# Splitting the shared up weights during the experts instead of in the last stage's first batch

### What is the reference?

```python
y = jnp.einsum('ecf,efh->ech', jax.nn.silu(g) * u, w_down)      # 32 experts, 256 slots each
...
sh = jax.nn.silu(x @ sw_gate) * (x @ sw_up) @ sw_down           # shared expert, all tokens
sh = jax.nn.sigmoid(x @ w_shared_gate) * sh
out = out + sh
```

### What does the change do?

The shared up weights are split in the experts. In experts 2, 4, ... 22 ScalarE makes the high part of one piece after its other weight copies, GpSimd makes the low part, and SyncE stores the pair to wu_split, all through one input tile and one output buffer. The host gives the raw weights as 11 contiguous pieces. In the last stage's first batch the up pieces are loaded split, as in all others. The expert loop is cut in two, with one pair of experts written out between them.

```diff
+        def both(r, f):
             one_expert(r * 2 + 1, 1, 2, r + 1)
-            one_expert(r * 2 + 2, 0, 2, r + 2)
+            one_expert(r * 2 + 2, 0, 2, r + 2, *f)
+        if pieces:
+            with eng.Fori(0, NFS - 1) as r:
+                both(r, (r,))
+            both(NFS - 1, (NFS - 1,))
+        with eng.Fori(NFS if pieces else 0, E // 2 - 2) as r:
+            both(r, ())
...
# experts, sync
-        def one_expert(e, half, more, uses):
+        def one_expert(e, half, more, uses, f=None):
+            if f is not None:
+                up_piece[1](f)
             if more == 2:
                 load(e + 2, half)
             else:
                 output_early[more]()
+            if f is not None and not (isinstance(f, int) and f == NFS - 1):
+                up_piece[0](f + 1)
             sp.wait_ge(y_made, (e + 1) * NCT)
...
# experts, gpsimd: after gate_lo(e + 1) and gather(e + 2)
+            if f is not None:
+                up_piece[0](f)
...
# experts, scalar: after down_hi(e + 1)
+            if f is not None:
+                up_piece[0](f)
             keep_y(e, half, uses)
...
# last stage, sync: up_piece is (load_up, store_wu)
+        def load_up(f):
+            if not isinstance(f, int):
+                sp.wait_ge(wu_stored, f * 16)
+            sp.dma_start(up_in[:], d["sw_up_part"](f)).then_inc(piece_loaded[U], 16)
         def store_wu(f):
             sp.wait_ge(piece_lo[U], f + 1)
-            sp.dma_start(d["wu_split"][f], wu[f % 2][:].bitcast(F32)).then_inc(wu_stored[f % 2], 16)
+            sp.dma_start(d["wu_part"](f), wu[0][:].rearrange("p q k f -> p (q k f)").bitcast(F32)).then_inc(wu_stored, 16)
...
-            for which in (U, D, G):
+            for which in (D, G):
                 if 1 <= f < NFS - AT[which]:
                     load_piece(which, f + AT[which])
-            if f + 1 < NFS:
-                store_wu(f + 1)
...
             for f in range(NFS):
+                if f + 2 < NFS:
+                    load_wu(b, half, f + 2)
                 if zero(b):
                     load_first(f)
-                elif f + 2 < NFS:
-                    load_wu(b, half, f + 2)
...
# last stage, scalar and gpsimd: the up pieces' weight_hi and weight_lo leave the first batch
...
# last stage, tensor
-                if zero(b):
-                    pe.wait_ge(piece_lo[which], f + 1)
-                elif which == U:
-                    pe.wait_ge(wu_loaded[i], (r * NFS + (half * NFS + f - NFS) // 2 + 1) * 16)
+                if which == U:
+                    pe.wait_ge(wu_loaded[i], (r * NFS + (half * NFS + f) // 2 + 1) * 16)
+                elif zero(b):
+                    pe.wait_ge(piece_lo[G], f + 1)
```

More of the change, by code:

```diff
@@ L1138, in expert_stage, with experts @@
     shared.update(e_y_done=y_done, e_y_made=y_made, e_y_stored=y_stored, e_wg_lo=wg_lo, e_wu_lo=wu_lo, e_wd_lo=wd_lo)
-    def experts(eng, one_expert):
+    def experts(eng, one_expert, pieces=False):
         one_expert(0, 0, 2, 1)
-        with eng.Fori(0, E // 2 - 2) as r:
+        def both(r, f):
             one_expert(r * 2 + 1, 1, 2, r + 1)
-            one_expert(r * 2 + 2, 0, 2, r + 2)
+            one_expert(r * 2 + 2, 0, 2, r + 2, *f)
[5 more added lines that the diff above has]
+            both(r, ())
         one_expert(E - 3, 1, 2, E // 2 - 1)
@@ L1187, in read_table, with main @@
             sp.dma_start(table[:], d["table"]).then_inc(table_loaded, 16)
-        def main(*early):
+        def main(up, *early):
+            up_piece.extend(up)
             output_early.extend(early)
-            experts(sp, one_expert)
-        output_early = []
+            up_piece[0](0)
+            experts(sp, one_expert, True)
+        output_early, up_piece = [], []
         return first_weights, second_weights, read_table, main
@@ L1217, in one_expert, with main @@
                 gather(e + 2, half)
+            if f is not None:
+                up_piece[0](f)
             if not more:
                 output_early[0]()
-        def main(early):
+        def main(up, early):
+            up_piece.append(up)
             output_early.append(early)
@@ L1224, in main @@
             gather(1, 1)
-            experts(pool, one_expert)
-        output_early = []
+            experts(pool, one_expert, True)
+        output_early, up_piece = [], []
         return main
@@ L1297, in first_gate_up, with main @@
             up_hi(0, 0, 1)
-        def main(early):
+        def main(up, early):
+            up_piece.append(up)
             output_early.extend(early)
-            experts(act, one_expert)
-        output_early = []
+            experts(act, one_expert, True)
+        output_early, up_piece = [], []
         return first_gate_up, lambda: down_hi(0, 0, 1), lambda: rows_hi(0, 0), main
@@ L1459, in output_stage @@
     wu = [at(f"s_wu{i}", [P, 2, KC, P], u, F32R) for i, u in enumerate((364, 372))]
+    up_in = at("s_up_in", [P, C], 404)
     wo = [at(f"s_wo{m}", [P, 2, C], 96 + 8 * m, F32R) for m in range(KC)]
@@ L1503, in output_stage @@
     wo_loaded, wo_hi, wo_lo = sem("s_wo_loaded"), sem("s_wo_hi"), sem("s_wo_lo")
-    wu_stored = [sem(f"s_wu_stored{i}") for i in range(2)]
+    wu_stored = sem("s_wu_stored")
     wu_loaded = [sem(f"s_wu_loaded{i}") for i in range(2)]
@@ L1573, in load_piece @@
             else:
-                src = chunk(d[("sw_gate", "sw_up")[which]].rearrange("(p k) f -> p k f", k=KC), f)
+                src = chunk(d["sw_gate"].rearrange("(p k) f -> p k f", k=KC), f)
                 dst = dst.rearrange("p (k f) -> p k f", k=KC)
@@ L1585, in load_wu @@
             i = (half * NFS + f) % 2
-            if isinstance(n, int) and n == NFS:
-                for k in range(2):
-                    sp.wait_ge(wu_stored[k], (NFS + 1 - k) // 2 * 16)
+            if isinstance(n, int) and n == 0:
+                sp.wait_ge(wu_stored, NFS * 16)
             wait(sp, up_done, n - 1)
@@ L1608, in during_last_but_one @@
             sp.wait_ge(shared["gate_stored"], 16 * B)
-            for which in (G, U, D):
-                load_piece(which, 0)
+            load_piece(G, 0)
+            load_wu(0, 0, 0)
+            load_piece(D, 0)
             load_zT(0)
@@ L1624, in during_last @@
             load_first_x(1)
-            load_piece(U, 1)
+            load_wu(0, 0, 1)
             load_piece(D, 1)
@@ L1630, in during_last @@
             load_first_x(3)
-            store_wu(0)
             load_piece(G, AHEAD + 1)
-            load_piece(U, 2)
         def load_first(f):
@@ L1691, in main @@
                 sp.wait_ge(out_stored[j], 16 * B)
-        return during_last, during_last_but_one, main
+        return (load_up, store_wu), during_last, during_last_but_one, main
     def gpsimd(pool):
@@ L1743, in weight_lo @@
             else:
-                pool.tensor_tensor(wu[f % 2][:, 1], piece[:, U, :].rearrange("p (k f) -> p k f", k=KC),
-                                   wu[f % 2][:, 0].bitcast(F32), ALU.subtract).then_inc(piece_lo[U], 1)
+                pool.tensor_tensor(wu[0][:, 1], up_in[:].rearrange("p (k f) -> p k f", k=KC),
+                                   wu[0][:, 0].bitcast(F32), ALU.subtract).then_inc(piece_lo[U], 1)
         def during_last():
             pool.wait_ge(shared["e_y_done"], (E - 1) * NCT)
-            weight_lo(U, 0)
             weight_lo(D, 0)
@@ L1753, in during_last @@
             pool.memset(mhalf[:], -0.5).then_inc(setup, 1)
-            weight_lo(U, 1)
             weight_lo(D, 1)
@@ L1759, in during_last @@
             att_lo(0, 0)
-            weight_lo(U, 2)
             pool.wait_ge(c_loaded, 32)
@@ L1767, in first_work @@
                 att_lo(0, (0, 2, 4, 7).index(f))
-            if 1 <= f < NFS - AT[U]:
-                weight_lo(U, f + AT[U])
             if f == 0:
@@ L1806, in main @@
             rounds(pool, one_round)
-        return during_last, main
+        return lambda f: weight_lo(U, f), during_last, main
     def scalar(act):
@@ L1856, in weight_hi @@
             elif which == U:
[L1857 to L1860, removed]
+                dst = wu[0][:, 0]
             else:
@@ L1864, in weight_hi @@
                 dst = wd[f][:, 0, :]
-            src = staged(which, f)
+            src = up_in[:] if which == U else staged(which, f)
             if which != D:
@@ L1870, in first_weights @@
         def first_weights(f):
-            if 1 <= f < NFS - AT[U]:
-                weight_hi(U, f + AT[U])
             if f < NFS - AT[D]:
@@ L1887, in one_round @@
                     att_hi(b, ((0, 2, 4, 7) if zero(b) else (1, 4, 7, 9)).index(f))
-                if zero(b) and f == 0:
-                    weight_hi(U, 2)
                 if f in (0, 2, 4, 6) and not zero(b):
@@ L1899, in last_first @@
         def last_first():
-            for which in (G, U, D):
+            for which in (G, D):
                 weight_hi(which, 0)
@@ L1911, in last_fourth @@
         def last_fourth():
-            weight_hi(U, 1)
```

(21 more changed lines are left out.)

### What does the profiler show before the change?

The page is one execution under the profiler, slowest core; times in us unless marked ns, Lnnn a source line. Parts: engine busy times, 40 slices in busy tenths (PEclk is TensorE's granted clock), DMA queues, the critical chain, the costliest instruction groups (busy, mean ns, idle before and its releaser), DMA issues.

```text
span 1693.8 us, 26093 instructions
## 1 busy us (share of the span) xinstructions
PE 1647.0 (97%) x8512; PEld 1402.2 (83%) x8512; DVE 1272.6 (75%) x1863; ACT 697.7 (41%) x1216; POOL 836.7 (49%) x691
## 2 busy tenths in 40 slices
PE   6999999998999999999998999999999999999999
PEld 4777888876999999999986788888788888888887
DVE  7989999997756555655579687676777768687776
ACT  5746555653766666666653212121221212112121
POOL 4587777774444444444457444251433525243351
PEclk9999999999999999999999999999999999999999
DMA  4544343424766666666687655454545343433431
GB/s 156 194 155 174 125 156 141 149 100 181 253 240 244 239 241 234 228 228 230 239 278 230 234 176 162 174 182 148 179 143 178 104 155 119 155 107 114 166 99 52
DMA packets 122420, 299.06 MB, mean 177 GB/s; under 512 B 19996, under 2 KB 31260, under 8 KB 117728
## 3 DMA queue, kind: packets, MB, share of 16 engines
q1 hardware_dynamic: 103104, 263.82, 43.6%
q0 software_dynamic: 18944, 33.66, 6.9%
q10 hardware_dynamic: 288, 0.52, 0.1%
HBM read 233.34 MB, written 81.35 MB: 186 GB/s over the span
## 4 chain that ended last, share of the span: by engine, by line
PE 74%; DVE 15%; issue 6%; ACT 2%; POOL 2%; another core or an unknown queue 0%; DMA 0%; DVEq 0%; POOLq 0%; ACTq 0%; SPq 0%
PE bank L2176 25%; PE bank L1400 16%; PE bank L2190 13%; PE bank L1427 8%; PE bank L2207 5%; PE bank L1024 4%; DVE mixf L719 3%; PE bank L1392 2%; DVE bank L687 1%; DVE st L667 1%; DVE mix L726 1%; DVE zT_lo L694 1%; DVE s_wg L2027 1%; PE bank L958 1%; DVE sr L740 1%
## 5 line engine op out<-in xcount | busy, mean ns | idle before, releaser
L1024 PE MATMUL bank<-mix,w 128*128 128x512 f32 x1488 | 353.7, 394 | 12.8 <-DVE ekv L735 7.6
L1024 PEld LDWEIGHTS bank<-mix,w 128*128 128x128 f32 x1488 | 277.0, 189 | 76.3 <-DVE ekv L735 5.8
L2176 PE MATMUL bank<-s_zT,s_wu 128*128 128x512 f32 x1056 | 256.7, 392 | 9.9 <-DVE bank L1932 9.9
L2190 PE MATMUL bank<-s_wd,s_h 128*128 128x512 f32 x1056 | 254.0, 390 | 1.1 <-DVE s_h L1938 1.1
L2176 PE MATMUL bank<-s_zT,s_wg 128*128 128x512 f32 x1056 | 253.7, 389 | 0.0
L2176 PEld LDWEIGHTS bank<-s_zT,s_wu 128*128 128x128 f32 x1056 | 199.5, 189 | 53.4 <-issue 11.9
L2190 PEld LDWEIGHTS bank<-s_wd,s_h 128*128 128x128 f32 x1056 | 198.4, 188 | 42.9 <-DVE s_h L1938 1.7
L2176 PEld LDWEIGHTS bank<-s_zT,s_wg 128*128 128x128 f32 x1056 | 198.2, 188 | 41.1
L1210 POOL TENSOR_TENSOR e_wg<-e_g_in,e_wg 128x1408 fp32r<-128x1408 f32 x31 | 100.7, 3249 | 212.6 <-ACT e_wg L1234 212.6
L1707 POOL DMA_INDIRECT s_picked<-y_rows,s_slot x128 | 140.6, 1099 | 78.3 <-DVE s_total L1988 39.1
L1816 ACT ACTIVATE s_act_g<-bank 128x512 f32<-128x512 f32 x88 | 52.5, 597 | 288.6 <-PE bank L2176 282.2
(11 more groups left out here) (188 smaller groups left out, 2489.3 us busy)
## 6 DMA issues: line engine op xcount, KB each, us to landing
s_wu<-wu_split SPq DMA_DIRECT2D x77, 512.0 KB
e_g_in<-in_w_gate SPq DMA_DIRECT2D x32, 704.0 KB
e_u_in<-in_w_up SPq DMA_DIRECT2D x32, 704.0 KB
e_d_in<-in_w_down SPq DMA_DIRECT2D x32, 512.0 KB
y_rows<-e_y SPq DMA_DIRECT2D x32, 512.0 KB, 2.9
s_zT<-zT_parts SPq DMA_DIRECT2D x16, 1024.0 KB, 6.8
zT_parts<-zT_hi SPq DMA_DIRECT2D x8, 1024.0 KB
zT_parts<-zT_lo SPq DMA_DIRECT2D x8, 1024.0 KB
```

The costliest lines, as they stand in the source:

```text
L1024: last = pe.matmul(pj[m][:], w[i][:, w_part, k, m * P:(m + 1) * P], mix[:, i % 2, k, x_part, :], start=(k == 0 and q == 0), stop=(k == KC ...
L2176: last = pe.matmul(into[:], w[:, w_part, k, :], zT[:, x_part, k, :], start=(q == 0 and k == 0), stop=(q == 2 and k == KC - 1))
L2190: last = pe.matmul(yp[j][:], h[:, i, h_part, j * P:(j + 1) * P], wd[f][:, w_part, :], start=(f == 0 and q == 0), stop=(f == NFS - 1 and q ...
```

### What were the times without the change?

| what | before |
|---|---|
| median of 3 runs | 1687.3 us |
| profiled execution, its own time | 1695.61 us |
| span in the profile | 1693.8 us |
| TensorE matmul busy | 1647.0 us (97%) |
| VectorE / ScalarE / GpSimd busy | 1272.6 / 697.7 / 836.7 us |
| mean granted TensorE clock | 0.996 |
| TensorE busy, 500 to 600 us (experts) | 100.00 of 100 us |
| TensorE busy, 890 to 950 us (first batch of the last stage) | 50.07 of 60 us |
| VectorE busy, 890 to 905 us | 14.13 of 15 us |
| DMA, 845 to 860 us | share 1.00, 333 GB/s |
| ScalarE copy of one shared up piece | 0.62 us |

### What was expected?

The prediction took TensorE, which never waits in the experts (about 13.7 us each), as the bound there. It summed 1687 + 51 (late loads) - 8 (last stage's first batch) = 1730 us, range 1703 to 1764 us.

### What happened to the run time?

Run time went up by 4.0%.

The changed kernel takes 1754.28 us (median of 4 runs, 1753.06 to 1757.34) against 1687.76 us before (4 runs). The ratio is 1.0395, with a 95% interval of 1.038 to 1.0411: 66.5 us slower.

What follows compares the result with a forecast made beforehand.

Steps and rivals of the forecast that it cites:

- The loads' lateness: Experts, sync queue: weight loads go out about 14 us later, so ScalarE stands about 6 us before the next expert's SiLU.
- The slack: Experts, ahead of the down product: its first operand is ready 2.2 us early, so about 4 us reach TensorE.
- The strongest way to the other side: Loads land within 4 us, experts lose nothing, first batch returns 9.9 us: 1677 us; faster by over 0.2% had chance 0.08.
- The term that was mis-sized: Experts: about 4 us of wait reach TensorE plus 0.6 through the row copies, 4.6 us eleven times, 51 us.
- the row copies: Experts, behind the down product's wait: 0.6 us more reach TensorE through these copies.
- a dip of the clock: Experts, high end of the range only: the clock dips after each gap, 7 us a time, 1764 us.
- What the last stage gives back: Last stage's first batch: of 9.9 us TensorE loses waiting for VectorE, 8 us come back.
- The work itself: Experts: about 2.0 us of added ScalarE and GpSimd work in every second expert, which both engines could carry.
- the likeliest case: Whole kernel: the predicted time of 1730 us, with chance 0.89 of being slower by over 0.2%.
- the central term: Experts: 4.6 us lost on TensorE, eleven times, 51 us in all.

### Why was the prediction right about the cause and short on its size?

The main cause: SyncE, which runs in order, waits to store an up piece before it issues the weight loads of the expert after next, and ScalarE makes that piece only at the end of the expert. The loads go out about 14.5 us later in the expert than otherwise (16.1 us after its start instead of 1.5), and ScalarE and then TensorE wait for them in eleven experts. TensorE's clock falls from 1.00 to 0.50 in ten of these waits and just behind the first. The waits cost 47.0 us and the slower down products 24.4; the last stage gives some 8 to 10 us back, and the kernel is 66.5 us slower. With the loads put ahead of that wait, and nothing else changed, the kernel took 1679.26 us instead of 1754.28; with the loads held back in the kernel before, and no piece split in the experts, it took 1761.27 us instead of 1687.5.

- *The loads' lateness.* Forecast: the loads go out about 14 us later, the gate weight lands about 7.2 us into the next expert (619, where TensorE began that expert at 611.79), and ScalarE stands about 6 us. Measured in the changed kernel: ScalarE could copy it 7.7 us into the expert (611.84 after 604.10), after a stand of 6.95. This step held, though its landing time came from the wrong size: the 4.2 us are of 512 KB, and the gate weight has 704 KB and took 5.2 us in median. The 5.7 us that the forecast left from issue to landing were 5.3. The Trainium skill, page "DMA: Bandwidth & Descriptors", section "Anatomy of one DMA — SWDGE (gpsimd) path", states that a semaphore wait is spent on the issuing sequencer before dispatch, and that the DMA engines only work off their queues. That section tells of DMAs that GpSimd issues. The trace agrees for SyncE's: the loads were issued at 606.53, right behind the store that SyncE had waited for at 605.98.
- *The slack.* Forecast: 2.2 us of the 6 are taken up, 4.0 us reach TensorE ahead of the down product. Measured: eleven waits, 47.0 us, 4.27 each. This step held too. The strongest way to the other side was that the loads land soon enough to cost nothing. In the changed kernel they did not; with the store still ahead of the loads but the piece made early in the expert they did, and the kernel took 1679.67 us.
- *The term that was mis-sized: 4.6 us an expert, 51 in all.* The expert stage grew by 74.1 us, 6.7 an expert. The forecast had 0.6 us behind the wait, for the row copies, and put a dip of the clock only into the high end of its range. The row copies cost nothing in the changed kernel: VectorE ended them at 622.74, and the down product held TensorE until 624.74. What stood behind the wait was the clock: it fell from 1.00 to 0.50, and the down product behind the wait ran 2.2 us longer, 164.5 us for all of them instead of 140.1, 24.4 us in all. With 47.0 of waits that makes 71.4 of the 74.1. With spare products in most of the wait the clock stayed at 1.00 in ten experts, the down products took 141.7 us, and the kernel took 1740.32 us; only there did the next expert stand for the row copies, about 0.35 us each time. The Trainium skill, page "TensorE: Matmul & The Clock Gate", section "HAM oscillation — how this bites in real kernels", describes a loop in which each wait for a DMA puts the array back to its low clock, so that the cost is paid again in every step. The trace agrees, with 0.50 in the down product of eleven experts; here TensorE waits for VectorE's result behind a late load.
- *What the last stage gives back.* Forecast: 8 us. Measured: 9.7 us between the two profiles (828.3 to 818.6), of which TensorE's waits for VectorE account for 6.4 (9.9 to 3.5). Much of the rest is the clock again: before, one up product there ran at half clock behind a wait of 3.04 us and took 5.46 us instead of 2.88; the mean granted clock of the first batch was 0.97 and is 1.00 now. The old last stage varies: with the loads held back and no piece split in the experts it took 826.6 us. The whole kernel with the loads put first gained 8.2 us, so this term held. Which of the splits, stores and queue places that went away from the first batch gave it, no run took apart.
- *The work itself.* Forecast: the other engines carry the added splits. With all of them in the experts and the loads in time, the experts took 435.8 us, as before, so this held.

The sum: 1687 + 51 - 8 was forecast, +74 - 10 was measured by the stages of the two profiles. The time of 1754.28 us lies within the range of 1703 to 1764, 24 us above the likeliest case, nearly all of it the clock that the central term left out. The 6.7 us an expert are close to the 7 us with a dip of the clock that the forecast kept for its high end, so the range held by a cause that it named. Its bounds do not follow from their terms, though: with 8 us taken back, 3 us a time give 1712 and not 1703, and 7 us a time give 1756; 1764 takes nothing back.

### What carries over to other kernels?

Put prefetches ahead of stores in the order of an in-order issuing engine wherever the store waits for work of the current step: here the same bytes and the same splits cost 66.5 us in one order and gave 8.2 us in the other. When a change adds a wait to a queue, ask at what time that wait ends and what stands behind it, and hold that against the time from load to use (12.8 us here). When an idle gap is forecast on TensorE, price the products behind it at the low clock as well: 4.3 us of gap cost 6.7.

### What did the runs show of the hardware?

- Waits of 3.8 to 4.8 us lowered TensorE's granted clock from 1.00 to 0.50. In the expert shown it came back only some 4.7 us after TensorE had started again (618.33 to about 623). With 28 products of unused results in the gap, and 1.27 us of idle time left, the clock stayed at 1.00.
- Subtracts of VectorE and GpSimd with all inputs in SBUF (the on-chip memory) ran, where they met, as if one had to end before the other could start. VectorE's subtract of the up weights (1408 columns) took 1.61 us where GpSimd's gate subtract was over (at 610.95, in the kernel with the loads put first). In the changed kernel it took 2.14 us begun at 595.21, with GpSimd at work until 595.87, and 3.10 us begun at 614.84, where the late loads had GpSimd at work until 616.46: it ended 1.48 us after GpSimd's both times. The other way round, GpSimd's subtract of an up piece, 1.28 us at its fastest before the change, took 1.82 us at the end of an expert and 2.67 in the middle of one (in the kernel with the piece made early), and ended 1.16 and 1.15 us after the VectorE subtract that had begun first. The Trainium skill, page "GPSIMD Engine Reference", section "Key points", states that GpSimd shares its SBUF interfaces with VectorE, with contention where a VectorE instruction has two SBUF inputs; these durations agree.
